# A four-layer graph network with routed experts on one core: the tables of places that order its engine programs, set anew

## The chip, the cores and the metric

The kernel runs on one core of one Trainium2 chip. The metric is the device time of one execution in microseconds (us), the median of several runs. Three runs of the kernel before gave 1852.02, 1858.64 and 1866.58 us, so its time is 1858.64 us. One more execution was recorded by the hardware profiler; every row below comes from that one.

## What is computed

The input is 64 graphs of 128 nodes with 128 features, and a 128x128 integer matrix of edge kinds for each. Four layers follow each other; each normalizes, mixes the nodes of a graph by a masked softmax, adds the result to x, normalizes again, sends each node through one or two of eight expert networks, and adds that. All of it is float32.

```python
def reference(x, adj, ...):
    x = x + gnn_0(layernorm(x), adj, ...)      # Q, K, V, softmax, two small dense steps with swish and layernorm
    x = x + ffn_0(layernorm(x), ...)           # top 2 of 8 experts, hidden 512, gelu
    x = x + gnn_1(layernorm(x), adj, ...)      # leaky scores, softmax, relu
    x = x + ffn_1(layernorm(x), ...)           # top 1, hidden 512, relu
    x = x + gnn_2(layernorm(x), adj, ...)      # source and target scores, softmax, relu
    x = x + ffn_2(layernorm(x), ...)           # top 2, hidden 512, relu
    x = x + gnn_3(layernorm(x), adj, ...)      # four score matrices, picked by adj == 1, 2, 3, 4
    x = x + ffn_3(layernorm(x), ...)           # top 2, hidden 256, gelu, experts added with weight 1
    return x

def ffn_0(x, Wg, bg, W1, b1, W2, b2):          # the others alike
    top_w, top_i = top_k(x @ Wg + bg, 2); w = one_hot(top_i) weighted by softmax(top_w)
    for e in range(8):
        out = out + w[:, e:e+1] * (gelu(x @ W1[e] + b1[e]) @ W2[e] + b2[e])
```

## The kernel before, in words

**Halves and sides.** The work is cut into halves of 8 graphs, eight to a layer: half h belongs to layer h // 8. A half's mixing needs only its own graphs. The experts are run on sides (`SIDE`, L44): halves 0-1, 2-4 and 5-7 of a layer, so 16, 24 and 24 graphs. In the last layer they are 16, 24 and 16 graphs, and its half 7 (h = 31) is not routed: all eight experts are computed for it, in 16 dense units. A side is written k.s here: 2.1 is the second side of the third layer.

**A half's steps.** On PE (TensorE) these are, with letters as used below:
- A: transposes of the normalized input (L681); B, C, D: products of the mixing; in the last layer S0 to S3: the four score products
- E: transposes of the softmax (L672), F: the product with it
- R: transposes of what is routed (`route_transpose_pe`, L295), L: the gate's logits (L303), K: the ranks of the chosen experts' rows (`route_rank_pe`, L329 to L332)

DVE (VectorE) does the residual (`residual_dve`, L598 to L614), the normalizations (`norm_dve`, L222 to L249), the choice of experts (L382 to L426), the rows' places (L441 to L477) and the plan of a side (`plan_dve`). ACT (ScalarE) evacuates and does the softmax's exponentials (L734) and the hidden activations (L1055). POOL (GpSimd) sends a half's rows into the experts' buffer by indirect DMAs (`route_pool`, L488: 16 for a half, 8 where one expert is taken) and gathers the results of the layer before (`gather_pool`, L506, as many).

**A side's tiles.** Sent rows are cut into tiles of 128 rows: 39, 55 and 55 in layers 0 and 2, 23, 31 and 31 in layer 1, and 39, 55 and 39 in the last. SP loads a tile's rows, PE transposes them in fours (L964), multiplies up (L974) and down (L986), DVE copies each tile's expert weights (L1100) and adds the bias (L1107), and SP stores four tiles at a time. A side can begin only when the last of its halves has been sent and its plan stands, and the gather of a half waits for the last four stores of its side in the layer before. Between two layers SP loads the next layer's experts (`load_experts`, L1850).

**What sets the order.** Nothing is scheduled at run time. Each engine runs one list in order, and that list is made by `Woven`, which takes, from several generators of steps, always the one with the smallest place:

```python
first = min(left, key=lambda p: p[:2])        # Woven.run
return self.h + x + float(np.interp(x, KNOTS, PACE[self.k]))   # Half.at
```

A step of half h has place h + x, bent by the layer's row of `PACE`. A side's tiles are spread evenly over its `WINDOWS` (in halves from the layer's begin), the experts' loads stand at `RELOAD`, the dense units over `DENSE_WINDOWS`, and the last gathers and residuals at `FINISH`. A smaller place on one engine says only that the instruction comes earlier in that engine's list: it still waits for its semaphores, and everything behind it in the list waits with it.

Of the kernel before, what the change touches and what calls it, by code (L numbers as in the profile page):

```python
# [104 lines left out]
class Half:  # L105
# [16 lines left out]
    def at(self, x):  # L122

        return self.h + x + float(np.interp(x, KNOTS, PACE[self.k]))

# [366 lines left out]
def gather_pool(g, S, T, R):  # L492


    k = T.k - 1
    side = SIDE[k][T.n]
    R.tiles.stored(g, S, k, side)
    g.wait_ge(S["placed"], STREAM[k] + side + 1)
    for u in T.us:
        if T.old:  # L500
            g.wait_ge(S["y_used"], T.block[u] - U)
        y = R.yin[u][:, 0:GB * TOPK[k] * P].rearrange("p (g c d) -> p g c d", g=GB, c=TOPK[k])
        for j in range(GB):
            for c in range(TOPK[k]):
                n = T.n * HG + (u - T.us[0]) * GB + j
                g.indirect_dma_start(y[:, j, c, :], None, R.ybuf[k % 2][side][0:TILES[k][side] * P, :],  # L506
                                     bass.IndirectOffsetOnAxis(ap=R.slot_y[:, c, n:n + 1], axis=0)).then_inc(S[f"y{u}"], 16)
# [8 lines left out]
def block_rows(ap, block):  # L516
# [2 lines left out]

WINDOWS = [[(5.363, 7.097), (7.381, 9.191), (10.834, 12.101)],
           [(5.204, 7.161), (7.471, 9.064), (10.258, 12.231)],
           [(5.257, 7.728), (7.75, 9.952), (10.028, 12.683)],
           [(5.301, 7.028), (7.498, 9.573), (9.74, 11.967)]]
RELOAD = [12.718, 12.526, 12.835]

KNOTS = np.arange(-1.75, 3.51, 0.25)
PACE = [[-0.204, -0.376, -0.342, -0.482, -0.651, 0.037, -0.174, -0.003, -0.024, -0.238, 0.014, -0.026, -0.069, -0.038, 0.014, -0.027, -0.048, 0.168, 0.179, 0.422, 14.598, 16.47],
# [3 lines left out]

DENSE_WINDOWS = [(36.388, 38.16)]

FINISH = [(31.395, 33.053), (32.823, 34.187), (34.487, 35.005), (37.411, 36.578), (38.292, 37.19), (39.751, 37.326), (41.739, 43.881), (48.238, 38.379)]


def load_x(s, S, T, R):
    for u in T.us:  # L540
        if T.old and T.h - 2 < HALVES:
            s.wait_ge(S["xT_ps"], T.block[u] - U)
            s.wait_ge(S["xb"], T.block[u] - U)
        elif T.old:
            s.wait_ge(S["y_used"], T.block[u] - U)
        if T.k:
            s.wait_ge(S[f"stored{u}"], T.loaded - 16 * (HALVES // 2))
        s.dma_start(R.xin[u], block_rows(R.xres if T.k else R.x_dram, T.dram(u))).then_inc(S[f"x{u}"], 16)
# [9 lines left out]
def loads_sync(s, S, T, R):  # L558
# [5 lines left out]
    elif not T.dense:  # L564
        yield FINISH[T.n][0] - 0.05
        load_x(s, S, T, R)
# [286 lines left out]
class Stream:  # L853


    def __init__(self, k, side, t0):
# [5 lines left out]
        self.qn = self.quads[-1] + 1  # L862
        self.start, self.end = (HALVES * k + at for at in WINDOWS[k][side])
        self.H, self.NC = HID[k], HID[k] // P
# [15 lines left out]
class Dense:  # L880


    def __init__(self, n):
        self.T, self.nth = Half(HALVES * (LAYERS - 1) + n), DENSE.index(n)
        self.units = range(self.nth * UG * E, (self.nth + 1) * UG * E)
        self.start, self.end = DENSE_WINDOWS[self.nth]
        self.H, self.NC = HID[-1], HID[-1] // P
# [865 lines left out]
class Finish(Mix):  # L1753

    def pool(self, g):
        if self.T.dense:
            return
        yield FINISH[self.T.n][0]
        gather_pool(g, self.S, self.T, self.R)
# [31 lines left out]
class Weights:  # L1791
# [64 lines left out]
    def sync(self, s, S):  # L1856
# [312 lines left out]
```

## Time and profile before

| | before |
|---|---|
| median of 3 runs | 1858.64 us (1852.02 to 1866.58) |
| the profiled execution | 1849.67 us |
| its span on the core | 1847.9 us |
| PE busy | 1568.4 us, 85% of the span |
| DVE, ACT, POOL busy | 1279.2, 1157.5, 1080.3 us |
| mean granted TensorE clock | 0.916 |

The span runs from the first to the last instruction; 1.8 us of the profiled execution lie around it. PE is the busiest engine. Since the kernel's engines work through lists in a fixed order, the rows to look at are those on which PE stands idle, and the stretches between the end of one side and the begin of the next, where no tile fills PE's time.

### The profile page before, as it was taken

Reading aid. Unit: us, or ns where it says so; the run is one execution under the profiler, and the core shown is the slowest. Engines: PE = TensorE matmul, PEld = TensorE weight load, DVE = VectorE, ACT = ScalarE, POOL = GpSimd, SP = SyncE. Lnnn points to the kernel's source line nnn. Section 1 sums busy time; section 2 is a strip of 40 time slices with the busy share of each in tenths; the row PEclk is TensorE's granted clock in tenths of the full one; section 3 lists DMA queues with packets and bytes.
Section 4 is the critical chain, followed back from the end, with each engine's and each line's share of the span. In section 5 each row is a group of like instructions: output and inputs, shape, how many; then the busy total and the mean of one; then the engine's idle time right before and its main releaser. Section 6 shows DMA issues by size and latency. Waiting matters only on the chain.

```text
span 1847.9 us, 42805 instructions
## 1 busy us (share of the span) xinstructions
PE 1568.4 (85%) x12116; PEld 1439.9 (78%) x12140; DVE 1279.2 (69%) x5208; ACT 1157.5 (63%) x3470; POOL 1080.3 (58%) x1012
## 2 busy tenths in 40 slices
PE   3666699899979998999779789899989977868898
PEld 3455589898858997879669688899989977768876
DVE  5788877867584557776867768655857677866544
ACT  2455577766747765667557557677767756757552
POOL 3146643473678227765577688646367437776675
PEclk8677799999979998999979889999989989979999
DMA  5311231332234327342332643343343254344553
GB/s 150 113 45 64 75 120 59 105 115 78 81 118 123 100 69 228 116 135 60 106 96 94 208 128 101 102 132 104 96 139 111 79 167 142 118 137 127 166 164 98
DMA packets 248136, 211.06 MB, mean 114 GB/s; under 512 B 37585, under 2 KB 202082, under 8 KB 247906
## 3 DMA queue, kind: packets, MB, share of 16 engines
q1 hardware_dynamic: 208738, 130.67, 23.9%
q0 software_dynamic: 27648, 56.68, 10.1%
q10 hardware_dynamic: 11520, 20.98, 3.1%
q8 instruction: 104, 1.70, 0.4%
q14 instruction: 126, 1.03, 0.2%
HBM read 117.23 MB, written 90.96 MB: 113 GB/s over the span
## 4 chain that ended last, share of the span: by engine, by line
PE 59%; ACT 10%; DVE 10%; POOL 8%; issue 7%; DMA 3%; SPq 1%; ACTq 1%; DVEq 0%; POOLq 0%
PE hid L974 18%; PE xy L986 17%; PE ps L705 9%; POOL sb_yin L506 5%; ACT sb_x_hT L1055 3%; POOL routed_rows L488 3%; PE xy L964 2%; ACT sb_pr L734 2%; PE ps L681 2%; PE ps L690 2%; PE ps L303 2%; PE xy L1029 2%; PE hid L1016 2%; DVE sb_stats L222 1%; DVE sb_xw L614 1%
## 5 line engine op out<-in xcount | busy, mean ns | idle before, releaser
L1055 ACT ACTIVATE sb_x_hT<-hid,sb_wall 128x128 f32<-128x128 f32 x1798 | 522.8, 378 | 316.5 <-PE hid L974 311.7
L488 POOL DMA_INDIRECT routed_rows<-sb_send,sb_slot x432 | 445.9, 1032 | 320.2 <-DVE sb_slot L477 194.6
L506 POOL DMA_INDIRECT sb_yin<-expert_rows,sb_slot_y x432 | 426.6, 987 | 223.3 <-issue 128.0
L986 PE MATMUL xy<-sb_wall,sb_x_hT 128*128 x3596 | 504.4, 281 | 36.8 <-ACT sb_x_xT L1048 18.5
L974 PE MATMUL hid<-sb_x_xT,sb_x_w 128*128 128x128 f32 x3596 | 504.0, 281 | 20.7 <-DVE sb_x_w L1100 12.8
L986 PEld LDWEIGHTS xy<-sb_wall,sb_x_hT 128*128 128x128 f32 x3596 | 446.7, 193 | 56.0 <-issue 54.2
L974 PEld LDWEIGHTS hid<-sb_x_xT,sb_x_w 128*128 128x128 f32 x3596 | 457.7, 197 | 30.0 <-issue 18.0
L1100 DVE COPY sb_x_w<-sb_wall 128x512 f32 (+1 forms) x516 | 217.7, 427 | 295.3 <-PE hid L974 275.0
L1107 DVE TENSOR_TENSOR sb_x_y<-xy,sb_b 128x128 f32<-128x128 f32 x516 | 114.1, 281 | 72.5 <-PE xy L986 69.6
L681 PE MATMUL ps<-sb_const,sb_xn 128*128 128x128 f32 x384 | 62.9, 311 | 88.9 <-DVE sb_xn L249 78.7
L681 PEld LDWEIGHTS ps<-sb_const,sb_xn 128*128 128x128 f32 x384 | 49.9, 159 | 94.9 <-DVE sb_xn L249 62.0
L964 PE MATMUL xy<-sb_const,sb_x_row 128*128 128x128 f32 x516 | 85.9, 292 | 37.7 <-DMA sb_x_row<-routed_rows 37.7
L1048 ACT ACTIVATE sb_x_xT<-xy 128x512 f32<-128x512 f32 (+1 forms) x132 | 79.9, 606 | 59.8 <-PE xy L964 59.6
L715 ACT ACTIVATE sb_tT<-ps 128x512 f32<-128x512 f32 x160 | 90.5, 611 | 23.8 <-PE ps L681 16.5
L581 POOL TENSOR_SCALAR sb_mask<-sb_adj 128x512 bf16<-128x512 int32 x48 | 74.4, 1567 | 50.2 <-DMA sb_adj<-adj 49.8
L1242 POOL TENSOR_TENSOR sb_sc<-sb_sc,sb_lnf_w 128x512 f32<-128x512 f32 x16 | 20.5, 1294 | 137.5 <-DVE sb_sc L249 129.4
L964 PEld LDWEIGHTS xy<-sb_const,sb_x_row 128*128 128x128 f32 x516 | 66.4, 153 | 40.0 <-issue 38.0
L222 DVE BATCH_NORM_STATS2 sb_stats<-sb_xw 128x6 f32<-128x128 f32 x448 | 93.1, 275 | 0.1
L734 ACT ACTIVATE sb_pr<-sb_sc,sb_softmax 128x128 f32<-128x128 f32 x192 | 74.4, 405 | 5.9 <-DVE sb_softmax L726 5.8
L672 PE MATMUL ps<-sb_const,sb_pr 128*128 128x128 f32 x256 | 49.6, 331 | 31.6 <-ACT sb_pr L734 31.2
L303 PEld LDWEIGHTS ps<-sb_gate,sb_tT 128*128 128x128 f32 x512 | 66.2, 209 | 5.9 <-ACT sb_tT L344 5.8
L303 PE MATMUL ps<-sb_gate,sb_tT 128*128 128x8 f32 x512 | 66.6, 266 | 3.8 <-ACT sb_tT L344 3.8
(263 smaller groups left out, 2637.9 us busy)
## 6 DMA issues: line engine op xcount, KB each, us to landing
sb_x_row<-routed_rows SPq DMA_DIRECT2D x516, 64.0 KB
expert_rows<-sb_x_y SPq DMA_DIRECT2D x120, 256.0 KB
sb_adj<-adj SPq DMA_DIRECT2D x64, 256.0 KB, 3.4
residual<-sb_xw ACTq DMA_DIRECT2D x64, 256.0 KB, 2.2
sb_xin<-residual SPq DMA_DIRECT2D x62, 256.0 KB, 2.7
sb_wall<-F_w SPq DMA_DIRECT2D x48, 256.0 KB
routed_rows<-sb_pad SPq DMA_DIRECT2D x120, 64.0 KB, 1.6
routed_rows<-sb_send,sb_slot POOLq DMA_INDIRECT x432
```

Source lines behind the costliest of these rows:

```text
L222: last = v.bn_stats(st[:, j, :], tile)
L303: last = pe.matmul(R.ps[u][:, g * E:(g + 1) * E], R.tT[u][:, g * P:(g + 1) * P], R.wg[T.k], start=True, stop=True)
L488: g.indirect_dma_start(R.xbuf[T.side], bass.IndirectOffsetOnAxis(ap=R.slot[:, c, n:n + 1], axis=0), R.send[u][:, j, :], None).then_inc(S[f ...
L506: g.indirect_dma_start(y[:, j, c, :], None, R.ybuf[k % 2][side][0:TILES[k][side] * P, :], bass.IndirectOffsetOnAxis(ap=R.slot_y[:, c, n:n ...
L681: last = pe.transpose(R.ps[u][:, g * P:(g + 1) * P], src[u][:, g * P:(g + 1) * P], R.ident)
L705: last = pe.matmul(ps[:, c], lhs[u][:, c], b, start=(row is None and (hide is None or g == 0)), stop=(hide is None and (row is None or g = ...
L964: last = pe.transpose(X.xy[(q + 1) % 2][:, i * P:(i + 1) * P], X.row[q % 4][:, i, :], R.ident)
L974: last = pe.matmul(X.hid[n % 2][:, cs], X.w[n % 3][:, cs], X.xT[q % 2][:, t:t + P], start=True, stop=True)
L986: last = pe.matmul(y, X.hT[n % 2][:, c * P:(c + 1) * P], R.wall[:, bass.ds(e * Y.WB + (Y.H + c * P), P)], start=(c == 0), stop=(c == Y.NC ...
L1055: last = a.activation(X.hT[n % 2][:, cs], X.hid[n % 2][:, cs], func, bias=R.wall[:, bass.ds(e * Y.WB + (Y.WC + c), 1)])
L1100: v.tensor_copy(X.w[n % 3][:, 0:Y.H], R.wall[:, bass.ds(e * Y.WB, Y.H)]).then_inc(S["w"], Y.up(n))
L1107: last = v.tensor_tensor(X.y[q % 2][:, i, :], X.xy[q % 2][:, i * P:(i + 1) * P], R.b2[:, bass.ds(e[(QUAD * q + i) % IDS] * P, P)], ALU.add)
```

## The change

Only the tables of places change. Of each a line or two:

```diff
-WINDOWS = [[(5.363, 7.097), (7.381, 9.191), (10.834, 12.101)],
+WINDOWS = [[(5.464, 7.002), (7.399, 8.974), (10.677, 11.944)],
...
-           [(5.301, 7.028), (7.498, 9.573), (9.74, 11.967)]]
-RELOAD = [12.718, 12.526, 12.835]
+           [(5.393, 7.205), (8.077, 9.391), (11.316, 12.456)]]
+RELOAD = [12.583, 12.657, 13.285]
...
-        [-0.042, -0.205, -0.339, 0.743, 0.78, 0.597, 0.402, 0.221, 0.229, 0.411, 0.178, 0.115, 0.152, 0.07, 0.161, 0.122, 0.248, 0.03, 0.235, 0.435, 10.829, 18.151]]
+        [-0.125, 0.805, 0.831, 0.804, 0.613, 0.771, 0.586, 0.378, 0.557, 0.496, 0.289, 0.132, 0.185, 0.082, 0.321, 0.128, -0.011, 0.048, 0.393, 1.459, 13.172, 16.227]]
...
-DENSE_WINDOWS = [(36.388, 38.16)]
+DENSE_WINDOWS = [(36.65, 38.056)]
...
-FINISH = [(31.395, 33.053), (32.823, 34.187), (34.487, 35.005), (37.411, 36.578), (38.292, 37.19), (39.751, 37.326), (41.739, 43.881), (48.238, 38.379)]
+FINISH = [(31.758, 33.101), (33.026, 35.053), (35.588, 35.982), (35.913, 36.641), (37.939, 36.907), (41.109, 37.406), (44.177, 42.368), (43.19, 40.497)]
```

Every engine keeps its instructions, except that ACT has 26 instead of 24 table loads, since two more turns between exponentials and activations lie in its list. What moves is shown at three places.

**End of side 0.1, on PE and POOL.** On PE, L672 is E of half 8 and L974 with L986 are tiles of side 0.1; L681 is A of half 9. Before:

```order
L986 MATMUL xy<-sb_wall,sb_x_hT 128x128
L672 MATMUL ps<-sb_const,sb_pr 128x128 x8
L974 MATMUL hid<-sb_x_xT,sb_x_w 128x128 x4
L986 ISA
L986 MATMUL xy<-sb_wall,sb_x_hT 128x128
```

And now:

```order
L986 MATMUL xy<-sb_wall,sb_x_hT 128x128
L672 MATMUL ps<-sb_const,sb_pr 128x128 x8
L705 MATMUL ps<-sb_v,sb_tT 128x128 x8
L681 MATMUL ps<-sb_const,sb_xn 128x128 x8
L701 MATMUL ps<-sb_wb_parts,sb_ones_b 128x512
L705 MATMUL ps<-sb_ww,sb_tT 128x128 x4
```

The last two tiles of side 0.1 stood behind E of half 8; now every tile of the side stands ahead of it, and E is followed by F (L705 of sb_v) and half 9. On POOL this is the whole difference of its list, around the gathers (L506) and sends (L488) of these halves and the last steps of layer 0's mixing (L1242, L1246):

```order
 L581 TENSOR_SCALAR sb_mask<-sb_adj 128x512 x2
+L506 DMA sb_yin<-expert_rows,sb_slot_y 128x128 x16
 L1242 TENSOR_TENSOR sb_sc<-sb_sc,sb_lnf_w 128x512 x2
 L1246 TENSOR_TENSOR sb_xw<-sb_xw,sb_sc 128x512 x2
-L506 DMA sb_yin<-expert_rows,sb_slot_y 128x128 x16
 L488 DMA routed_rows<-sb_send,sb_slot 26624x128 x16
 L581 TENSOR_SCALAR sb_mask<-sb_adj 128x512 x2
+L506 DMA sb_yin<-expert_rows,sb_slot_y 128x128 x16
```

The gathers of halves 8 and 9 move ahead of the last mixing steps of halves 6 and 7. Everywhere else POOL's list is as it was.

**Ahead of side 2.2, on PE.** L329 is the first product of K of half 23, the last half of the side; the tiles are those of side 2.1. Before, K stood after tile 45 of the side's 55, with this behind it:

```order
L329 MATMUL ps<-sb_chosen,sb_tri_b 128x64
L330 MATMUL ps<-sb_before_b,sb_ones_b 128x64
...
L335 MATMUL ps<-sb_before_b,sb_ones_b 128x8
L337 MATMUL ps<-sb_chosen,sb_ones_b 128x8 x8
L974 MATMUL hid<-sb_x_xT,sb_x_w 128x128 x4
L986 ISA
```

Now, after tile 42, with the transposes of the next four tiles' rows right behind it:

```order
L329 MATMUL ps<-sb_chosen,sb_tri_b 128x64
L330 MATMUL ps<-sb_before_b,sb_ones_b 128x64
...
L335 MATMUL ps<-sb_before_b,sb_ones_b 128x8
L337 MATMUL ps<-sb_chosen,sb_ones_b 128x8 x8
L974 MATMUL hid<-sb_x_xT,sb_x_w 128x128 x4
L964 MATMUL xy<-sb_const,sb_x_row 128x128 x4
```

Three tiles more lie between K and the begin of side 2.2, and R and L of half 24, which stood behind the begin, now stand ahead of it.

**Begin of side 3.1, on PE.** L672 and L705 of sb_xn are E and F of half 30; the first L964 is the begin of side 3.1. Before:

```order
L672 MATMUL ps<-sb_const,sb_pr 128x128 x8
L705 MATMUL ps<-sb_xn,sb_tT 128x128 x8
L964 MATMUL xy<-sb_const,sb_x_row 128x128 x4
L974 MATMUL hid<-sb_x_xT,sb_x_w 128x128 x2
L964 MATMUL xy<-sb_const,sb_x_row 128x128 x4
```

And now:

```order
L672 MATMUL ps<-sb_const,sb_pr 128x128 x8
L705 MATMUL ps<-sb_xn,sb_tT 128x128 x8
L329 MATMUL ps<-sb_chosen,sb_tri_b 128x64
L330 MATMUL ps<-sb_before_b,sb_ones_b 128x64
...
L681 MATMUL ps<-sb_const,sb_xn 128x128 x8
L705 MATMUL ps<-sb_tT,sb_q 128x128 x8
L705 MATMUL ps<-sb_tT,sb_k 128x128 x8
L705 MATMUL ps<-sb_tT,sb_q 128x128 x8
L964 MATMUL xy<-sb_const,sb_x_row 128x128 x4
```

K of half 29, A of half 31 and its score products S0 to S2, which stood behind the begin of the side among its tiles, now stand ahead of it.

## Rows read from the trace of the kernel before

**Rows 1.** The page, engines: busy us, share of the span, instructions.

```profile
PE 1568.4 (85%) x12116; PEld 1439.9 (78%) x12140; DVE 1279.2 (69%) x5208; ACT 1157.5 (63%) x3470; POOL 1080.3 (58%) x1012
```

**Rows 2.** Waits of PE, whole span: total us, times, longest.

```profile
PE ps L681 <- DVE sb_xn L249: 78.7, 14, 11.9
PE xy L964 <- DMA sb_x_row<-routed_rows: 37.7, 8, 9.6
PE ps L672 <- ACT sb_pr L734: 31.2, 36, 3.6
```

**Rows 3.** Windows: length, PE, PEld, DVE, ACT, POOL busy us, granted clock, DMA.

```profile
508.70:559.60 50.90, 37.52 (x194) 27.80 (x195) 42.06 (x182) 23.41 (x54) 37.12 (x36) 0.73 0.37 115
900.60:943.60 43.00, 22.90 (x145) 20.25 (x144) 32.26 (x132) 17.05 (x53) 31.72 (x27) 0.68 0.30 94
1039.30:1076.90 37.60, 21.14 (x108) 18.03 (x108) 25.83 (x103) 15.65 (x48) 25.21 (x22) 0.68 0.72 215
1311.00:1344.60 33.60, 25.05 (x231) 24.29 (x229) 24.91 (x101) 21.08 (x60) 21.48 (x21) 0.92 0.37 116
1496.20:1632.70 136.50, 100.35 (x739) 92.49 (x737) 105.47 (x438) 82.11 (x225) 101.33 (x101) 0.88 0.47 140
...
1732.80:1841.40 108.60, 103.60 (x671) 83.38 (x671) 48.17 (x156) 51.35 (x120) 76.20 (x79) 0.97 0.48 144
```

**Rows 4.** Page's costliest groups, one line: busy us, mean ns, idle before.

```profile
L974 PE MATMUL hid<-sb_x_xT,sb_x_w 128*128 128x128 f32 x3596 | 504.0, 281 | 20.7 <-DVE sb_x_w L1100 12.8
```

**Rows 5.** Timeline of PE near 0.1's end: start, length, [idle before].

```profile
531.77 1.11 PE L672 MATMUL ps<-sb_const,sb_pr 128*128 128x128 f32 x4 [0.88 <-ACT sb_pr L734]
...
544.91 1.94 PE L681 MATMUL ps<-sb_const,sb_xn 128*128 128x128 f32 x8 [7.38 <-DVE sb_xn L249]
```

**Rows 6.** Groups of POOL, 500 to 560 us: busy, mean ns, idle before.

```profile
L506 POOL DMA_INDIRECT sb_yin<-expert_rows,sb_slot_y x18 | 18.3, 1017 | 17.6 <-DMA expert_rows<-sb_x_y 12.5 <-issue 5.0
```

**Rows 7.** Timeline of PE, first row transposes of 1.1, 1.2, 2.0, 2.2, 3.1.

```profile
808.66 0.63 PE L964 MATMUL xy<-sb_const,sb_x_row 128*128 128x128 f32 x4 [2.36 <-DMA sb_x_row<-routed_rows]
...
943.59 0.66 PE L964 MATMUL xy<-sb_const,sb_x_row 128*128 128x128 f32 x2 [8.98 <-DMA sb_x_row<-routed_rows]
...
1075.00 1.09 PE L964 MATMUL xy<-sb_const,sb_x_row 128*128 128x128 f32 x4 [4.88 <-DMA sb_x_row<-routed_rows]
...
1344.63 1.09 PE L964 MATMUL xy<-sb_const,sb_x_row 128*128 128x128 f32 x4 [7.82 <-DMA sb_x_row<-routed_rows]
...
1632.73 1.09 PE L964 MATMUL xy<-sb_const,sb_x_row 128*128 128x128 f32 x4 [9.63 <-DMA sb_x_row<-routed_rows]
```

**Rows 8.** Timeline of PE between sides 1.1 and 1.2.

```profile
908.38 1.94 PE L681 MATMUL ps<-sb_const,sb_xn 128*128 128x128 f32 x8 [4.28 <-DVE sb_xn L249]
...
920.47 1.07 PE L295 MATMUL ps<-sb_const,sb_send 128*128 128x128 f32 x8 [2.66 <-DVE sb_send L249]
...
925.12 1.12 PE L672 MATMUL ps<-sb_const,sb_pr 128*128 128x128 f32 x4 [3.58 <-ACT sb_pr L734]
```

**Rows 9.** Timeline of PE, K of half 23.

```profile
1310.96 0.19 PE L329 MATMUL ps<-sb_chosen,sb_tri_b 128*128 128x64 bf16 x1
```

**Rows 10.** Timeline of POOL, first and last send of half 23.

```profile
1317.02 1.72 POOL L488 DMA_INDIRECT routed_rows<-sb_send,sb_slot  x1 [24.91 <-DVE sb_slot L477]
...
1338.11 0.97 POOL L488 DMA_INDIRECT routed_rows<-sb_send,sb_slot  x1 [0.30 <-issue]
```

**Rows 11.** Groups of POOL, 1490 to 1635 us.

```profile
L506 POOL DMA_INDIRECT sb_yin<-expert_rows,sb_slot_y x55 | 53.5, 974 | 51.1 <-DMA expert_rows<-sb_x_y 34.9 <-issue 16.2
L488 POOL DMA_INDIRECT routed_rows<-sb_send,sb_slot x48 | 50.1, 1044 | 14.6 <-issue 14.6
```

**Rows 12.** Timeline of DVE, residual of half 31, its first group.

```profile
1617.81 2.19 DVE L614 SCALAR_TENSOR_TENSOR sb_xw<-sb_yin,sb_wts,sb_xin 128x128 f32<-128x128 f32 x8
```

**Rows 13.** Timeline of PE, S2 of half 31.

```profile
1661.65 1.95 PE L705 MATMUL ps<-sb_tT,sb_q 128*128 128x128 f32 x16
```

**Rows 14.** Groups of ACT, table loads ahead of exponentials: busy, mean, idle before.

```profile
L734 ACT ACT_TABLE_LOAD x6 | 7.7, 1283 | 0.1
```

More of the change, by code:

```diff
@@ L518, in block_rows @@
     return ap[block:block + 1, :, :].rearrange("b p c -> p (b c)")
-WINDOWS = [[(5.363, 7.097), (7.381, 9.191), (10.834, 12.101)],
-           [(5.204, 7.161), (7.471, 9.064), (10.258, 12.231)],
-           [(5.257, 7.728), (7.75, 9.952), (10.028, 12.683)],
-           [(5.301, 7.028), (7.498, 9.573), (9.74, 11.967)]]
-RELOAD = [12.718, 12.526, 12.835]
-KNOTS = np.arange(-1.75, 3.51, 0.25)
-PACE = [[-0.204, -0.376, -0.342, -0.482, -0.651, 0.037, -0.174, -0.003, -0.024, -0.238, 0.014, -0.026, -0.069, -0.038, 0.014, -0.027, -0.048, 0.168, 0.179, 0.422, 14.598, 16.47],
[3 rows of a table removed]
-DENSE_WINDOWS = [(36.388, 38.16)]
-FINISH = [(31.395, 33.053), (32.823, 34.187), (34.487, 35.005), (37.411, 36.578), (38.292, 37.19), (39.751, 37.326), (41.739, 43.881), (48.238, 38.379)]
+WINDOWS = [[(5.464, 7.002), (7.399, 8.974), (10.677, 11.944)],
+           [(4.989, 7.567), (7.701, 8.756), (10.174, 12.156)],
+           [(5.182, 7.648), (7.767, 10.102), (10.139, 12.922)],
+           [(5.393, 7.205), (8.077, 9.391), (11.316, 12.456)]]
+RELOAD = [12.583, 12.657, 13.285]
+KNOTS = np.arange(-1.75, 3.51, 0.25)
+PACE = [[-0.237, -0.404, -0.115, -0.015, -0.115, -0.176, -0.241, -0.083, -0.05, -0.23, -0.06, -0.062, -0.063, 0.076, -0.019, -0.114, 0.203, 0.078, 0.065, 0.516, 6.15, 10.141],
[3 rows of a table added]
+DENSE_WINDOWS = [(36.65, 38.056)]
+FINISH = [(31.758, 33.101), (33.026, 35.053), (35.588, 35.982), (35.913, 36.641), (37.939, 36.907), (41.109, 37.406), (44.177, 42.368), (43.19, 40.497)]
 def load_x(s, S, T, R):
```

4 rows, old and new, of the table PACE are left out of this document.

## The prediction, made before the changed kernel ran

> **What bounds the kernel now.** The profiled execution took 1849.67 us, its span 1847.9; the sum below is made against that execution, which lies 9.0 us (0.5%) under the median of 1858.64, and its difference is then carried to the median. About 1% (18.6 us) is what a measurement of this kernel tells from no change.
>
> I read the engines' busy times first [rows 1]. PE works 1568.4 us and is 85% of the span, so a new order, which leaves the work as it is, can give back no more than the 279.5 us in which PE stands idle. Then PE's waits [rows 2], to see what these are. The largest, 78.7 us in 14 waits, is A, the first step of a half, for its normalized input. Next, 37.7 us in only 8 waits, is the first row transpose of a side, which stands until the last half's rows have been sent and loaded. E for the softmax has 31.2 us in 36 waits. Then the windows between the end of a side (or the K that its successor needs) and the begin of the next [rows 3]: PE stands for 13.4, 20.1, 16.5, 8.6 and 36.2 us in the first five, 94.6 us in all, and its granted clock is 0.73, 0.68 and 0.68 in the first three, where no tile fills it. The sixth, behind the begin of side 3.2, has 5.0 us of idle time in 108.6: there PE is the end, and new places of dense units, last gathers and residuals change nothing that PE does not already hide. I cost them at 0; if a last residual came late, what is at stake is those 5.0 us.
>
> The duration that most terms use is a tile's work: 3596 records at L974 take 504.0 us [rows 4], 0.140 each. A tile of hidden 512 has eight at L974 and eight at L986, taken at the same price: 2.24 us. One of hidden 256 has half: 1.12 us.
>
> **Side 0.1 to 0.2.** Two tiles that stood behind E of half 8, which waits for its softmax [rows 5], now stand ahead of it: 2 x 2.24 = 4.5 us of PE work that the side's last store no longer waits for. That store is on the path: POOL waited 12.5 us for it before the gather of half 10 [rows 6]. Behind it on POOL stand, in this order still, the sixteen gathers and half 7's sixteen sends, about 1.3 us each (1017 ns and the issue between), and then the begin of 0.2. PE's own wait in that stretch is 7.38 us at A of half 10 [rows 5], longer than 4.5. So -4.5. The bounds are 0 (the gathers of 8 and 9, moved forward, are done before; but the mixing steps behind them may now be late) and -7.4.
>
> **Sides 1.0 to 1.2.** The begin of 1.1 gets more PE work ahead of it, which fills its wait of 2.36 us [rows 7]: -2. Then 1.1's tiles stand closer together, so the last store comes 6.2 us of PE work earlier. The path from there was store, the gather of half 18, its products on POOL, half 15's eight sends, begin of 1.2. PE waits 8.98 us at that begin [rows 7], and 4.28, 2.66 and 3.58 us at A, R and E of halves 16 and 17 on the way [rows 8]. But K of half 14 now stands later by about as much as the tiles are earlier, and its sends stand ahead of the gather on POOL. I take about half: -3.4, with bounds 0 and -9.0. Together -5.4.
>
> **Side 1.2 to 2.0.** The rows of 2.0 were loaded on SP behind a half's x, which waits for that half's residual; now they stand right behind the experts' load. The wait is 4.88 us [rows 7], and after it only the experts' load binds. -3, bounds 0 and -4.9. The begins of 1.0 and 3.0 keep their order and are bound by that load: 0. At 2.1 -0.5.
>
> **Side 2.1 to 2.2.** K of half 23 ran at 1310.96 [rows 9], its sends began 6.1 us later, after POOL had stood 24.91 us for their places, and ended at 1339.1 [rows 10]; 2.2 began at 1344.63 after a wait of 7.82 [rows 7]. K now stands three tiles earlier, 6.7 us. All 7.82 could go; but DVE, which works out the places, has one or two more of the tiles' weight copies ahead of them, and these wait for PE. -5, bounds 0 and -7.8.
>
> **Side 3.0 to 3.1.** POOL goes from one gather or send straight to the next until 3.1 begins: 53.5 + 50.1 us busy, the issue between, and 34.9 us of waiting for stores, nearly all of it one wait that ends as the window begins [rows 11]. Its list there is unchanged, so 3.1 cannot begin much before 1632.73 whatever PE does. What PE can do is fill the hole of 9.63 us [rows 7]. The change puts K of half 29, A of half 31 and S0 to S2 there: with A at 1.94 [rows 5] and each S at 1.95 [rows 13], 7.8 us. Yet these need the residual of half 31, which began on DVE at 1617.81 [rows 12]: two groups of 2.2 us, then statistics, normalization, and the places of half 29 in the same list. By the count of those DVE rows the input stands at about 1634; A, an evacuation, and three score steps take it to about 1645. All of 3.1 now stands behind that: it begins about 12 us late and has 7.8 us less to do afterwards. **+4**, with bounds -7.8 (the input is there in time) and +21 (below).
>
> **Elsewhere.** In the stretches full of tiles the exponentials get more tiles for cover, which takes some hundred ns off E's waits here and there; I leave it out. The two more table loads cost 1283 ns each [rows 14]: 2.6 us of ACT's time, of which I take half on the path, +1.3. The Trainium skill, ScalarE: Activation LUTs, "What ACT_TABLE_LOAD costs", has the same 1283 ns but adds a drain of 1380 ns for each switch of sets; by that the two are 5.3 us, and the term +2.6. The rows show 0.1 us idle ahead of six loads, so they do not bear the drain out there.
>
> **Sum:** -4.5 - 5.4 - 3 - 0.5 - 5 + 4 + 1.3 = -13.1 us, so 1836.6 for an execution like the profiled one and **1845.5** against the median: faster by 0.7%, which stays within 1%.
>
> **Rivals.**
>
> 1. *The gaps close in full.* Then 7.4 at 0.2, 2.4 + 9.0 at 1.1 and 1.2, 4.9 at 2.0, 7.8 at 2.2 and 7.8 at 3.1 give 39.3; less 1.3 and what a gap's next limit takes, say a fifth, 30 us: 1828. For it: each of those waits is of PE and stands alone, with one releaser. Against: in the third and fifth window it is a load and POOL that bind, and they stay.
> 2. *POOL's list binds every gap.* It changed by one pair of moves. If sends and gathers, not stores and K, set the begins of 0.2, 1.2 and 2.2, the first three terms go: about -0.5 - 3 + 4 + 1.3, so 1860, no change. For it: POOL is busy 37.1 of 50.9 and 31.7 of 43.0 us in the first two windows [rows 3]. Against: it waited 12.5 and 24.91 us there before it began [rows 6, 10]. The Trainium skill, SBUF — State Buffer, "two separate sides", says that a DMA issued by POOL cannot write its descriptors while DVE copies float32 within the buffer, so that about 620 ns become 3100. By that the copies that DVE now has beside half 23's sends could give back about 2.5 us each. The first send took 1.72 us and the last 0.97 [rows 10], and 48 of the last layer 1044 ns in the mean [rows 11], beside such copies: mostly not borne out.
> 3. *Half 31 holds up side 3.1.* Before, S2 of half 31 began 43.8 us after the residual [rows 12, 13], with tiles between. If DVE's and ACT's steps need as much without them, S2 ends at 1663.6, and 3.1 begins at about 1665: +32 late, less 7.8 filled and less 3 that the sends behind it gain by the earlier K: +21 for this term, and with it 1862. That is slower than the median; if the chains in layers 1 and 2 gain nothing either, 1876. It decides from a begin of 3.1 about 28 us late (13.1 + 4 + 7.8 + 3), near 1661: from there it eats the other gains. For it: the whole side stands behind a step that is one half ahead of it. Against: of the 43.8 us, most was PE's tiles and copies paced by them.
>
> **Numbers.** Forecast 0.47, its own range 1834 to 1856; rival 1 0.26; rival 2 0.14; rival 3 0.13. Faster by over 1% is below 1840: rival 1 and a quarter of the forecast, 0.38. Slower by over 1% is above 1877: half of rival 3, and what I have not seen in lists that moved in thousands of places, 0.11. Within 1%: 0.51. The range reaches from rival 1 with a little of the clock that shorter gaps may give back to between rival 3's two ends: 1823 to 1868.
>
> **What will show it.** In the profile after: the first row transposes of 0.2, 1.2 and 2.2 earlier against the one before by about 4.5, 5.4 and 5 us, with waits of PE that are shorter by that; the long wait of POOL ahead of half 23's sends shorter by 5; side 3.1's first transposes without a wait of their own, but S0 to S2 of half 31 ahead of them with waits for DVE, ending near 1645 less what was gained before; from the begin of 3.2 the same 108 us. The forecast is wrong if the begins keep their distances (rival 2), if 3.1 begins later than 28 us late (rival 3), or if the waits at A over the whole span, 78.7, fall by more than 20 us, which would be a gain outside the gaps that I have not priced.

## The result and the profile after

The changed kernel takes 1837.87 us (median of 4 runs, 1837.0 to 1840.4) against 1858.99 for the kernel before (1852.02 to 1866.58); the ratio is 0.9902, 95% interval [0.9874, 0.9931]. It is faster by 1.0%, 12.8 to 23.4 us of 1859. Forecast were 13.1 us, within 1%, and 1845.5: the direction is met, the size roughly, and the change lies on the border of that 1%.

The two profiled executions lie closer together: 1840.40 against 1849.67, spans 1838.6 and 1847.9. The kernel before had been profiled in an execution faster than any of its timed runs. So of the gain the two traces show 9.3 us, and a sum of single steps read from them cannot be expected to give more.

First the page of the changed kernel, engines, to set beside [rows 1]:

```profile
PE 1567.2 (85%) x12116; PEld 1436.3 (78%) x12140; DVE 1283.2 (70%) x5208; ACT 1159.6 (63%) x3472; POOL 1096.8 (60%) x1012
```

The instructions are the same in number, but for the two table loads. POOL is busy 16.5 us longer with its 1012; why was not found. PE's idle time is 1838.6 - 1567.2 = 271.4 us against 279.5, so nearly all that the traces differ by is waiting of PE. Its waits over the whole span, to set beside [rows 2] (total us, times, longest):

```profile
PE ps L681 <- DVE sb_xn L249: 85.6, 16, 13.0
PE ps L672 <- ACT sb_pr L734: 24.0, 32, 2.7
PE xy L964 <- DMA sb_x_row<-routed_rows: 23.7, 9, 9.6
...
PE hid L974 <- DVE sb_x_w L1100: 18.7, 6, 9.5
```

The waits at the first row transposes of a side fell from 37.7 to 23.7 us and those at E from 31.2 to 24.0. Those at A rose by 6.9 and those for a tile's weights from 12.8 to 18.7. The order fills the holes at the begins of sides, and part of what it wins returns at other steps: the wait of 4.88 us at the first row transposes of 2.0, for example, is gone, and 9.46 us of waiting stand at its first product instead.

Next the windows from the end of a side, or the K that the next side needs, to the next begin, chosen by the same events as [rows 3] (length, PE, PEld, DVE, ACT, POOL busy, clock, DMA):

```profile
509.50:562.60 53.10, 39.18 (x203) 29.56 (x204) 43.15 (x194) 27.30 (x73) 42.64 (x40) 0.74 0.40 123
894.70:940.80 46.10, 30.00 (x180) 25.41 (x180) 39.93 (x131) 22.84 (x69) 33.77 (x28) 0.78 0.28 87
1027.60:1067.90 40.30, 20.65 (x130) 18.00 (x129) 28.23 (x110) 16.99 (x52) 33.56 (x29) 0.74 0.78 241
1301.70:1338.60 36.90, 33.78 (x305) 32.84 (x306) 31.47 (x127) 27.39 (x83) 19.97 (x19) 0.98 0.37 114
1485.90:1626.10 140.20, 107.56 (x804) 98.77 (x802) 115.71 (x476) 92.99 (x249) 104.92 (x102) 0.87 0.48 141
1712.50:1725.20 12.70, 2.91 (x24) 2.31 (x22) 7.14 (x22) 1.06 (x2) 6.76 (x7) 0.64 0.55 158
1725.20:1832.40 107.20, 104.29 (x671) 84.40 (x671) 46.68 (x151) 51.40 (x120) 70.48 (x73) 0.96 0.47 137
```

None of the five windows ahead of a begin that have their rows in [rows 3] got shorter. Four of them got fuller: PE works 30.0 us instead of 22.9 between 1.1 and 1.2, 33.8 instead of 25.1 ahead of 2.2, 107.6 instead of 100.4 ahead of 3.1; only ahead of 2.0 it is 20.7 instead of 21.1. What has been done there is missing among the tiles behind the begin. That is why the begin of a side alone is a bad measure, and why the following table has the ends too. Its times are those of the first product at L974 of a side, and of the end of its last at L986:

| side | first product before, after | last before, after |
|---|---|---|
| 0.1 | 364.1, 373.3 (+9.2) | 508.7, 509.5 (+0.9) |
| 0.2 | 561.0, 564.0 (+3.0) | 689.2, 693.5 (+4.3) |
| 1.0 | 724.5, 729.0 (+4.5) | 799.6, 814.5 (+14.9) |
| 1.1 | 810.1, 824.8 (+14.7) | 900.6, 894.7 (-6.0) |
| 1.2 | 945.4, 942.4 (-3.1) | 1039.3, 1027.6 (-11.8) |
| 2.0 | 1076.9, 1068.0 (-8.8) | 1188.8, 1172.8 (-16.0) |
| 2.1 | 1196.0, 1186.0 (-10.0) | 1329.7, 1329.5 (-0.2) |
| 2.2 | 1346.5, 1340.9 (-5.6) | 1496.2, 1485.9 (-10.3) |
| 3.0 | 1527.5, 1510.7 (-16.8) | 1605.6, 1595.7 (-9.9) |
| 3.1 | 1634.6, 1627.5 (-7.1) | 1727.1, 1712.5 (-14.7) |
| 3.2 | 1734.7, 1727.1 (-7.6) | 1783.4, 1776.1 (-7.3) |

The first row transposes on PE, to set beside [rows 7] (2.0 has its wait at the first product now, for the weight copies on DVE):

```profile
940.84 0.75 PE L964 MATMUL xy<-sb_const,sb_x_row 128*128 128x128 f32 x4 [2.02 <-DMA sb_x_row<-routed_rows]
...
1068.03 2.05 PE L974 MATMUL hid<-sb_x_xT,sb_x_w 128*128 128x128 f32 x8 [9.46 <-DVE sb_x_w L1100]
...
1338.62 1.08 PE L964 MATMUL xy<-sb_const,sb_x_row 128*128 128x128 f32 x4 [1.43 <-DMA sb_x_row<-routed_rows]
...
1626.13 0.63 PE L964 MATMUL xy<-sb_const,sb_x_row 128*128 128x128 f32 x4 [1.83 <-DMA sb_x_row<-routed_rows]
...
1725.24 1.09 PE L964 MATMUL xy<-sb_const,sb_x_row 128*128 128x128 f32 x4 [9.60 <-DMA sb_x_row<-routed_rows]
```

8.98, 4.88, 7.82 and 9.63 us were before what is now 2.02, 9.46 (at the product), 1.43 and 1.83. The last row is new: 3.2 began after a wait of 2.5 us and now begins after one of 9.60.

### The profile page after: what moved, and what is told of

Same layout as the page of the kernel before. It is cut to its first block, busy times and chain, and to the rows that moved or that the text cites. A ratio compares the mean times of both kernels' runs of the same rounds, so it can differ in the third digit from the quotient of the medians.

```text
span 1838.6 us, 42801 instructions
## 1 busy us (share of the span) xinstructions
PE 1567.2 (85%) x12116; PEld 1436.3 (78%) x12140; DVE 1283.2 (70%) x5208; ACT 1159.6 (63%) x3472; POOL 1096.8 (60%) x1012
## 4 chain that ended last, share of the span: by engine, by line
PE 49%; POOL 18%; DVE 10%; issue 10%; ACT 8%; DMA 3%; SPq 1%; ACTq 1%; DVEq 0%; POOLq 0%
PE hid L974 15%; PE xy L986 15%; POOL routed_rows L488 10%; PE ps L705 8%; POOL sb_yin L506 6%; ACT sb_x_hT L1055 3%; DVE sb_stats L222 2%; PE xy L964 2%; PE ps L681 2%; ACT sb_pr L734 2%; PE xy L1029 2%; PE ps L690 2%; PE hid L1016 2%; DMA sb_yin<-expert_rows,sb_slot_y 1%; DVE sb_xn L249 1%
## 5 line engine op out<-in xcount | busy, mean ns | idle before, releaser
L488 POOL DMA_INDIRECT routed_rows<-sb_send,sb_slot x432 | 455.9, 1055 | 281.7 <-DVE sb_slot L477 155.7
L506 POOL DMA_INDIRECT sb_yin<-expert_rows,sb_slot_y x432 | 435.3, 1008 | 207.8 <-issue 127.7
L986 PE MATMUL xy<-sb_wall,sb_x_hT 128*128 x3596 | 508.0, 282 | 37.0 <-ACT sb_x_hT L1055 18.7
L974 PE MATMUL hid<-sb_x_xT,sb_x_w 128*128 128x128 f32 x3596 | 504.8, 282 | 26.6 <-DVE sb_x_w L1100 18.7
L986 PEld LDWEIGHTS xy<-sb_wall,sb_x_hT 128*128 128x128 f32 x3596 | 449.2, 194 | 57.5 <-issue 55.9
L974 PEld LDWEIGHTS hid<-sb_x_xT,sb_x_w 128*128 128x128 f32 x3596 | 457.2, 197 | 35.9 <-issue 20.8
L681 PE MATMUL ps<-sb_const,sb_xn 128*128 128x128 f32 x384 | 63.4, 316 | 88.9 <-DVE sb_xn L249 85.6
L681 PEld LDWEIGHTS ps<-sb_const,sb_xn 128*128 128x128 f32 x384 | 51.5, 163 | 94.2 <-DVE sb_xn L249 67.8
L1242 POOL TENSOR_TENSOR sb_sc<-sb_sc,sb_lnf_w 128x512 f32<-128x512 f32 x16 | 24.2, 1519 | 145.1 <-DVE sb_sc L249 129.7
L964 PE MATMUL xy<-sb_const,sb_x_row 128*128 128x128 f32 x516 | 83.8, 287 | 23.8 <-DMA sb_x_row<-routed_rows 23.7
L964 PEld LDWEIGHTS xy<-sb_const,sb_x_row 128*128 128x128 f32 x516 | 64.6, 149 | 26.1 <-issue 25.3
L672 PE MATMUL ps<-sb_const,sb_pr 128*128 128x128 f32 x256 | 50.2, 338 | 24.5 <-ACT sb_pr L734 24.0
L303 PEld LDWEIGHTS ps<-sb_gate,sb_tT 128*128 128x128 f32 x512 | 61.5, 196 | 6.1 <-ACT sb_tT L344 5.9
L303 PE MATMUL ps<-sb_gate,sb_tT 128*128 128x8 f32 x512 | 62.7, 258 | 2.8 <-ACT sb_tT L344 2.8
```

The lines of the kernel that those rows point to most:

```text
L303: last = pe.matmul(R.ps[u][:, g * E:(g + 1) * E], R.tT[u][:, g * P:(g + 1) * P], R.wg[T.k], start=True, stop=True)
L488: g.indirect_dma_start(R.xbuf[T.side], bass.IndirectOffsetOnAxis(ap=R.slot[:, c, n:n + 1], axis=0), R.send[u][:, j, :], None).then_inc(S[f ...
L681: last = pe.transpose(R.ps[u][:, g * P:(g + 1) * P], src[u][:, g * P:(g + 1) * P], R.ident)
L964: last = pe.transpose(X.xy[(q + 1) % 2][:, i * P:(i + 1) * P], X.row[q % 4][:, i, :], R.ident)
L974: last = pe.matmul(X.hid[n % 2][:, cs], X.w[n % 3][:, cs], X.xT[q % 2][:, t:t + P], start=True, stop=True)
L986: last = pe.matmul(y, X.hT[n % 2][:, c * P:(c + 1) * P], R.wall[:, bass.ds(e * Y.WB + (Y.H + c * P), P)], start=(c == 0), stop=(c == Y.NC ...
```

## The experiments

All ratios are to the kernel before, with their 95% intervals; the changed kernel's is 0.9902 [0.9874, 0.9931].

**One layer's places at a time.** If each layer's rows of the tables carried their own part of the gain, they could be put in singly. Three kernels take the new row of `WINDOWS`, `PACE` and `RELOAD` for one layer:

```diff
-WINDOWS = [[(5.363, 7.097), (7.381, 9.191), (10.834, 12.101)],
+WINDOWS = [[(5.464, 7.002), (7.399, 8.974), (10.677, 11.944)],
...
-RELOAD = [12.718, 12.526, 12.835]
+RELOAD = [12.583, 12.526, 12.835]
...
```

> Only the first layer's places are the new ones (its windows, pace and the load of the next experts). Theory of shares: each layer's places cost or save what the two traces show in that layer's own stretch; from the begin to the first product of side 1.0 the changed kernel lost 4.5 us (724.5 against 729.0), so this is 4 to 5 us slower than before. Rival, give and take: a begin that comes earlier or later is evened out at the next begin that POOL or the experts' load binds, so no layer alone moves the end by more than 3 us.

> Only the second layer's places are the new ones. Shares: between the first products of sides 1.0 and 2.0 the changed kernel gained 13.3 us (352.4 against 339.0), so this is about 13 us faster than before. Rival, give and take: within 3 us of before.

> Only the third layer's places are the new ones. Shares: from the first product of side 2.0 to the end of side 2.2, whose stores release POOL's six batches, the changed kernel gained 1.5 us, and to the first product of side 3.0 it gained 8.0, of which POOL's batches keep all but 1.5: 1 to 3 us faster than before. Rival, that the experts' load for the last layer counts: 8 us faster.

Measured: 1.0078 [1.0041, 1.0115], 1.0133 [1.0095, 1.0170] and 1.0163 [1.0118, 1.0209]. Each of these layers alone makes the kernel slower, by 14, 25 and 30 us of 1855. Both views fall. The largest losses stand at the borders of the layers: with the second layer's places alone, side 0.2 takes from 569.1 to 715.5 us instead of 561.0 to 689.2. PE has hardly more to do there (1086 records of products against 1056), but it waits 10.4 us for weight copies of DVE, which it did not wait for before, and its granted clock is 0.94 instead of 1.00. That the new places of halves 8 and on, which fall among the tiles of the old window of 0.2, make these copies late is likely but not shown. With the third layer's, the worst is one wait ahead of side 3.0, on PE:

```profile
1569.63 1.09 PE L964 MATMUL xy<-sb_const,sb_x_row 128*128 128x128 f32 x4 [25.61 <-issue]
```

The last layer's places alone were not tried.

**Pairs and threes of layers.** The same exchange with layers 2 and 3 new, with 1 to 3 new, and with 0 and 1 new:

```diff
-           [(5.301, 7.028), (7.498, 9.573), (9.74, 11.967)]]
-RELOAD = [12.718, 12.526, 12.835]
+           [(5.393, 7.205), (8.077, 9.391), (11.316, 12.456)]]
+RELOAD = [12.718, 12.526, 13.285]
...
```

> The places of the third and the last layer, of the dense units and of the last gathers are the new ones; the first two layers keep the old. Shares: what the last layer loses (from 3.0's first product to the end +7.9 us) takes back what the third gained (8.0), so 0 against before, within 2 us. Rival, that the new begin of side 3.1, with half 31's steps ahead of it, costs nothing: 4 us or more faster than the kernel with the third layer's places alone.

> The changed kernel with the old places of the first layer alone. Shares: the changed kernel lost about 4 us there, so this is 4 us faster than the changed kernel, near 1834 on a chip where that takes 1838. Rival, tables that fit only each other: the old places of half 7 and the new ones of half 8 block each other as they did with one layer exchanged, and this is 10 us or more slower than the changed kernel.

> The new places of the first two layers with the old ones of the last two. If what the two pairs of layers give adds up (the last two alone gave 0.9981), this is at 0.992, 14 us faster than before. Rival, that the old places of half 15 and the new ones of half 16 are needed together as at the other borders: slower than before by 10 us or more.

Measured: 0.9981 [0.9959, 1.0003], 1.0011 [0.9984, 1.0038] and 1.0063 [1.0030, 1.0095]. The first does not decide: 1851.8 against 1854.7 us, between 7.6 less and 0.6 more, is compatible with the expectation (0, within 2 us), but the rival's sign has come true as well, since the kernel is 35 us faster than the one with the third layer's places alone (1887.2). (The 7.9 us in the expectation are 7.5 by the two traces.) The other two go the rival's way: with the old first layer under the new rest side 0.2 takes 151 us instead of 130, and the gain is gone; with the new first two layers under the old last two the kernel is 12 us slower (its interval reaches from 5.6 to 17.6) where the sum of the pairs asked for 14 us less. Old and new tables could not be mixed layer by layer here, and the gain cannot be divided among layers.

**The two tiles of side 0.1**, the forecast's first term by itself, in the kernel before:

```diff
-WINDOWS = [[(5.363, 7.097), (7.381, 9.191), (10.834, 12.101)],
+WINDOWS = [[(5.363, 7.097), (7.381, 9.1), (10.834, 12.101)],
```

> The kernel before, with one number changed: the window of side 0.1 ends at 9.1 instead of 9.191, so that its last two tiles stand ahead of E of half 8; POOL's list stays. The forecast's first term: the side's last store, on which POOL waited 12.5 us, comes 4.5 us earlier and so does the begin of side 0.2, 4 to 5 us faster at the end. Rival: those tiles were the cover of half 8's softmax or of half 6's sends, so POOL is not released earlier and nothing is gained, 0 to 1 us.

Measured: 1.0024 [1.0001, 1.0047], 10 runs, slower by 0 to 9 us. POOL's groups between 500 and 560 us:

```profile
L506 POOL DMA_INDIRECT sb_yin<-expert_rows,sb_slot_y x16 | 16.1, 1003 | 17.9 <-DMA expert_rows<-sb_x_y 13.4 <-issue 4.6
```

POOL waits 13.4 us for the store, not 8, and the side's last product ends at 510.1 instead of 508.7, though the side began 1.5 us earlier. With the tiles closer together PE has waits of 0.9 to 1.8 us at mixing steps and tiles among them that it had not had, 4.8 us in four of them; E of half 8 had waited 2.5 us between the tiles, so the side takes 2.9 us longer.

**The pad writes of side 3.2.** The new wait of 9.60 us has its cause on SP. The changed kernel's list there, and times (start, length, count):

```profile
1699.61 14.10 SPq L1161 DMA_DIRECT2D expert_rows<-sb_x_y  x4
1714.46 3.98 SPq L848 DMA_DIRECT2D routed_rows<-sb_pad  x8
1720.20 3.83 SPq L1155 DMA_DIRECT2D sb_x_row<-routed_rows  x6
```

L1161 are stores of side 3.1, the last of which waits for the side's end. The eight pad writes of the plan (L848) stand behind it, and the row loads wait until these have landed. Before, the pads stood ahead of the last three stores. One step moved, in `plan_sync`:

```diff
-    yield T.at(2.9)
+    yield T.at(2.9 if T.h != 30 else 2.7)
```

> The changed kernel with one step of SP moved: the eight pad writes of side 3.2 stand five stores ahead of the end of side 3.1 instead of behind its last store. If the new wait of 9.6 us at the begin of side 3.2 comes from these writes (issued at 1714.5, landed at about 1720, and only then the row loads), it falls to about 2.5 as before and the kernel is 6 to 7 us faster than the changed one. Rival, that the sends of half 30 or the plan end last there: 0 to 1 us.

Measured: 0.9859 [0.9821, 0.9896]; 1829.9 us. On SP:

```profile
1687.04 3.96 SPq L848 DMA_DIRECT2D routed_rows<-sb_pad  x8
1691.04 19.55 SPq L1161 DMA_DIRECT2D expert_rows<-sb_x_y  x5
1711.33 4.32 SPq L1155 DMA_DIRECT2D sb_x_row<-routed_rows  x8
```

The loads follow the last store at once. PE's wait at the begin is 2.38 us, and between the end of 3.1 and the begin of 3.2 lie 5.5 instead of 12.7 us, the 7 expected. The median is 0.43% lower, 8 us, though the two intervals overlap. The traces are clearer: from the end of 3.1 to the end of the span two traces of the changed kernel take 126.1 and 126.0 us and this one 121.5. A part of the wait comes back at the next step, the weights:

```profile
1714.92 1.09 PE L964 MATMUL xy<-sb_const,sb_x_row 128*128 128x128 f32 x4 [2.38 <-DMA sb_x_row<-routed_rows]
1718.98 1.19 PE L974 MATMUL hid<-sb_x_xT,sb_x_w 128*128 128x128 f32 x4 [2.97 <-DVE sb_x_w L1100]
```

**Half 31's scores behind the begin of side 3.1**, the forecast's term of +4, undone in the changed kernel:

```diff
-        return self.h + x + float(np.interp(x, KNOTS, PACE[self.k]))
+        return self.h + x + float(np.interp(x, KNOTS, PACE[self.k])) + (0.15 if self.h == 31 or (self.h == 30 and x > 1.5) else 0.0)
```

> The changed kernel with half 31 and the routing of half 30 put 0.15 later: A of half 31 stays ahead of side 3.1, S0 to S3 stand among its first tiles again, K of half 30 moves from tile 19 to tile 26. The forecast's term for side 3.1, that steps ahead of the begin hold it up by 12 us and cost 4 net: 3.1 begins several us earlier and the kernel is 2 to 4 us faster than the changed one. Rival, that half 31's steps fill a hole which POOL sets anyway: 3.1 begins 1 to 2 us earlier, three score steps (5.9 us) go back among the tiles, and the kernel is 3 to 5 us slower than the changed one.

Measured: 0.9951 [0.9926, 0.9975], 0.5% or 9 us slower than the changed kernel; the two intervals still touch. On PE:

```profile
1611.55 1.94 PE L681 MATMUL ps<-sb_const,sb_xn 128*128 128x128 f32 x8 [13.74 <-DVE sb_xn L249]
1618.54 1.09 PE L964 MATMUL xy<-sb_const,sb_x_row 128*128 128x128 f32 x4 [5.04 <-DMA sb_x_row<-routed_rows]
```

Side 3.0 had begun 7.0 us earlier than in the changed kernel's trace, although up to there the lists of PE, DVE, ACT and POOL are the same, and 3.1 begins 7.1 earlier: it gains nothing by having the scores out of its way, since its rows land no sooner. PE stands 13.74 + 5.04 us, and side 3.1 takes 93.9 us, where five traces with the scores ahead of it have 82.7 to 85.0. K of half 30, which the edit moves too, is not where the time goes: from the end of 3.1 to the first product of 3.2 lie 14.2 us, and 14.6 in the changed kernel. The rival's mechanism is right, and its price of 3 to 5 us was too low.

**The weights ahead of the residual, and the changed kernel again.** On top of the early pads one place of `FINISH`:

```diff
-FINISH = [(31.758, 33.101), (33.026, 35.053), (35.588, 35.982), ...]
+FINISH = [(31.758, 33.101), (33.026, 35.33), (35.588, 35.982), ...]
```

> The changed kernel with the pad writes of side 3.2 ahead of the end of side 3.1, and with a residual of the final stage moved from ahead of the first weight copies of side 3.2 to behind them (one place of FINISH, 35.053 to 35.33). With the pads alone PE waited 2.97 us for those copies; if these follow the residual's 2.6 us on DVE only because of the order, this is 2 to 3 us faster than the kernel with the pads alone, about 11 faster than the changed one. Rival: the residual that is later now delays the end, 0.

> The changed kernel itself, beside the three below. Both views of the gain expect about 18 us less than before (0.9902).

Measured: 0.9869 [0.9825, 0.9913], 1829.7 us, beside 0.9898 [0.9859, 0.9937], 1835.5 us, for the changed kernel on the same chip. The wait is gone:

```profile
1715.97 1.22 PE L974 MATMUL hid<-sb_x_xT,sb_x_w 128*128 128x128 f32 x4 [0.77 <-ACT sb_x_xT L1048]
```

Against the pads alone no difference can be seen in the times. In the stretch from the end of 3.1 to the end of the span it can: 118.7 us here, 121.5 with the pads alone. Both versions beat the changed kernel in the median; that either beats it by more than the spread is not shown by the intervals, and for both edits that stretch shows it.

**The first halves.** On top of both edits, the old pace of the first layer for its halves 0 to 3:

```diff
-        return self.h + x + float(np.interp(x, KNOTS, PACE[self.k]))
+        return self.h + x + float(np.interp(x, KNOTS, OLD_PACE_0 if self.h < 4 else PACE[self.k]))
```

> The kernel with both of these edits, and with the old pace of the first layer for its halves 0 to 3 alone. The changed kernel began its first side 3.6 us later than before and the second 9.5 us later. If the places of these four halves cause it and nothing later evens it out, this is 4 us or more faster than the kernel with the two edits. Rival, that POOL's sends and gathers between sides 0.1 and 0.2 take it back: within 2 us.

Measured: 0.9886 [0.9854, 0.9918], not faster. Side 0.0 began at 246.5 us, later still than 242.2 without the edit. What makes the first two sides of the changed kernel begin late was not found; going back to the old pace of these halves alone does not undo it. With all of the first layer's old places side 0.0 began at 236.6.

## Why the prediction was right, and which of its steps were not

The direction came true and the size roughly (0.7% forecast, 1.0% measured). The place where the gain was to come from, the waits at the begins of sides, is right in part: the waits at first row transposes fell by 14.0 us in the traces, against terms of -18.4 at such begins, but 5.9 us of that came back as waits for weights. Single terms missed on both sides, so that the sum of -13.1 came near the result is partly luck.

One pair of traces is a weak witness for a term of a few microseconds. Several of the kernels above have, in one stretch, the same lists on PE, DVE, ACT and POOL as the kernel before, or as the changed one. The table sets all their traces side by side (us; the number of traces in parentheses; from first product to first product where nothing else is said):

| stretch | forecast | old order | new order |
|---|---|---|---|
| begin to 1.0 | -4.5 | 718.7 to 724.5 (3) | 729.0 to 732.6 (5) |
| 1.0 to 1.2 | -5.4 | 218.0 to 220.9 (3) | 212.5 to 216.4 (6) |
| 1.2 to 2.0 | -3 | 131.2 to 132.0 (3) | 124.4 to 126.1 (6) |
| 2.0 to 2.1 | -0.5 | 119.1 to 120.6 (5) | 114.5 to 117.9 (6) |
| 2.1 to the end of 2.2 | -5 | 300.2 to 302.9 (5) | 294.7 to 300.0 (6) |
| end of 2.2 to 3.0 | 0 | 31.2 to 32.3 (5) | 24.8 to 25.6 (6) |
| end of 2.2 to the end of 3.1 | +4 | 230.9 to 237.4 (5) | 225.1 to 226.6 (5) |
| end of 3.1 to the end | 0 | 119.6 to 121.2 (6) | 126.0 to 126.1 (2) |

(The stretch ahead of 3.0 is a part of the one below it.) So the new order gains in every stretch from 1.0 to the end of 3.1, and loses ahead of 1.0 and behind 3.1. Point by point:

1. **Side 0.1 to 0.2, -4.5: wrong.** 0.2 begins 3.0 us later. Two steps failed. The side's end does not come earlier (509.5 us against 508.7), and the side's last store is not what POOL waits for. Before, the gather followed the end of the side by 3.8 us; now it follows by 4.5, because POOL gets there no sooner:

```profile
488.65 1.03 POOL L488 DMA_INDIRECT routed_rows<-sb_send,sb_slot  x1 [8.87 <-DVE sb_slot L477]
510.88 2.99 POOL L581 TENSOR_SCALAR sb_mask<-sb_adj 128x512 bf16<-128x512 int32 x2
514.04 1.06 POOL L506 DMA_INDIRECT sb_yin<-expert_rows,sb_slot_y  x1 [0.17 <-issue]
```

   The sends of half 6 wait 8.87 us for their places, begin at 488.65 (475.6 before) and end at 510.9, and the gather of half 10 follows without a wait. This is rival 2 at one place: from these sends on, POOL's list binds. By itself the moved pair of tiles gave nothing either.

2. **Sides 1.0 to 1.2, -5.4: size about right.** From the first product of 1.0 to that of 1.2 the change is -7.6 us (-4.5 with the second trace of the changed kernel), and the wait of 8.98 is 2.02. Where the working had half of the way blocked by K of half 14, its sends were indeed 8.6 us later (889.3 against 880.7), and the gather followed them without a wait.

3. **Side 1.2 to 2.0, -3: right sign, wrong limit.** -5.7 from first product to first product. The row transposes come without a wait now, as the term had it, but the experts' load does not bind after them: its last transfer was issued at 1043.06 us and landed 8.1 us later. PE's wait of 9.46 us is for weight copies, which on DVE stand behind a half's residual (L598), and that waits for POOL:

```profile
1062.34 3.16 DVE L1549 COPY_PREDICATED sb_yin<-sb_yin,sb_clip 128x512 f32<-128x512 uint8 x5 [1.79 <-POOL sb_yin L1535]
1065.39 1.28 DVE L598 TENSOR_TENSOR sb_xw<-sb_xin,sb_yin 128x512 f32<-128x512 f32 x2
1067.46 1.15 DVE L1100 COPY sb_x_w<-sb_wall 128x512 f32 x3 [0.79 <-DVE sb_xw L598]
```

   The failed step is "after it only the experts' load binds": the residual still binds, by another list. The gap from the end of 1.2 to 2.0 even grew by 2.9 us (40.5 against 37.5); the gain is that side 1.2 takes 85.2 us from first product to last instead of 93.9, which the term did not name.

4. **Side 2.1 to 2.2, -5: wrong as a begin, nearer at the side's end.** The wait fell from 7.82 to 1.43 us, but 2.2 begins only 6.0 us earlier where 2.1 had begun 10.5 earlier. The term took the wait's fall for a gain; it was work put there, 8.7 us more of PE, and it came back behind the begin: side 2.2 takes 145.0 instead of 149.8 us. To the end of 2.2 this pair of traces shows nothing (300.0 against 300.2); over all traces of the table the stretch is shorter, 297.6 us in the mean instead of 301.4. POOL's wait ahead of half 23's sends, which was to be shorter by 5 us, is 26.26 instead of 24.91. The risk named beside the term was real and larger. DVE from K's total to the places, before:

```profile
1312.48 0.17 DVE L438 COPY sb_total<-ps 128x8 f32<-128x8 f32 x1
...
1316.59 0.15 DVE L477 CAST sb_slot<-sb_r 128x8 int32<-128x8 f32 x1
```

   And in the changed kernel:

```profile
1303.54 0.17 DVE L438 COPY sb_total<-ps 128x8 f32<-128x8 f32 x1
...
1311.16 0.15 DVE L477 CAST sb_slot<-sb_r 128x8 int32<-128x8 f32 x1
```

   4.1 us became 7.6, with four weight copies between them instead of two.

5. **Sides 3.0 and 3.1, 0 and +4: both wrong.** The begin of 3.0 was said to keep its order and to be bound by the load. In the kernel before it was not the load: DVE's first weight copy at 1526.85 stood behind a residual that had waited 5.47 us for gathered rows. The new list of DVE puts the copies ahead of the residual, and only now they wait for the load. Before:

```profile
1522.48 1.14 DVE L614 SCALAR_TENSOR_TENSOR sb_xw<-sb_yin,sb_wts,sb_xin 128x128 f32<-128x128 f32 x4 [5.47 <-DMA sb_yin<-expert_rows,sb_slot_y]
...
1526.85 0.94 DVE L1100 COPY sb_x_w<-sb_wall 128x256 f32 x3 [0.62 <-issue]
```

   And in the changed kernel:

```profile
1508.66 0.76 DVE L1100 COPY sb_x_w<-sb_wall 128x256 f32 x3 [4.20 <-DMA sb_b<-F_b]
```

   So 3.0 begins 6.5 us earlier after the end of 2.2. That gives nothing by itself, since 3.1 waits for POOL, which starts from the end of 2.2.

   At 3.1 the sign was wrong. From the end of 3.0 to the end of 3.1 the changed kernel takes 116.8 us instead of 121.5, -4.7, and putting the scores back costs 9 us. The step that failed is the start of the chain: I took half 31's residual at 1617.81 from [rows 12], where it stood behind other work of DVE. In the new list:

```profile
1600.63 2.19 DVE L614 SCALAR_TENSOR_TENSOR sb_xw<-sb_yin,sb_wts,sb_xin 128x128 f32<-128x128 f32 x8
```

   17.2 us earlier, of which POOL's earlier gathers give 8.4 and DVE's order the rest. From there the durations were about right: A 13.2 us after it (16 assumed), the begin 12.3 after A (11 assumed). Counted from the last of half 28's sends on POOL, 3.1 begins 7.4 us later instead of 6.0: 1.4 late and not 12, while the side itself is 7.6 us shorter, as the term's 7.8 had it. So rival 1's price for this place, 7.8 us of work in the hole, is nearer. Rival 3's point of decision was never near.

6. **Side 3.2, costed at 0: wrong by 7 us.** The prediction looked at PE's, DVE's and POOL's lists at that begin and not at SP's, on which the pads had come to stand behind the store that ends last. To the end of the span 5.3 us of it are left (126.1 against 120.8). The sum was 8.7 us too high at 3.1 and 5 to 7 too low here; the two errors partly cancel, which is luck.

7. **Two table loads, +1.3: not tested.** They are there (3472 instructions of ACT instead of 3470); what they cost can't be told from these traces.

8. **Rival 1, 1828 us,** had the mechanism of the holes right at 3.1, not at 0.2 and 2.2. That the kernel with the pads moved is near its number, 1829.9, does not bear it out.

9. **Rival 2, 1860 us,** had the time wrong and more of the mechanism right than the forecast. In both kernels the first row transposes of 0.2, 1.2 and 2.2 come 5.5 to 6.1 us after the end of POOL's last send for that side. What it missed is that POOL's list itself comes earlier when its waits shrink: over the span those for places fell from 194.6 to 155.7 us and those for stores from 90.2 to 76.5.

## What to carry to other kernels

Where work is constant, cost a new order by the waits that it takes from the busiest engine over the whole program, and follow each side to its end: a begin that comes earlier by work put behind it gains nothing. For every moved begin, read the lists of all engines and queues that feed it, the one that copies weights and the one that issues DMAs too; pad writes of four microseconds behind the wrong store cost seven at the next begin. Tables that were set together may only work together: here half of them were no better than none, or worse. And put several traces beside each other before you believe a difference of a few microseconds.

## What the hardware showed beside that

The spread of the kernel before goes with the granted clock, under identical lists: in its 25 runs on one chip the slowest (1863.52 us) had a mean clock of 0.910 and the fastest (1846.34) one of 0.919. Up to 503 us the kernel with new places in layers 2 and 3 has the same instructions in the same order on PE, DVE, ACT and POOL. Windows at the begin of side 0.1, in the kernel before:

```profile
361.00:380.00 19.00, 16.24 (x119) 15.81 (x119) 9.10 (x26) 11.67 (x34) 6.92 (x6) 0.86 0.36 106
...
420.00:440.00 20.00, 16.33 (x123) 15.24 (x122) 12.11 (x58) 12.86 (x35) 2.48 (x2) 0.91 0.11 32
```

And in that kernel:

```profile
361.00:380.00 19.00, 16.25 (x141) 15.61 (x140) 10.88 (x35) 14.08 (x42) 8.57 (x8) 1.00 0.41 120
...
420.00:440.00 20.00, 19.15 (x161) 17.89 (x160) 14.08 (x74) 14.59 (x42) 2.26 (x2) 1.00 0.26 80
```

1.00 is the upper of the clock's two levels, 2.4 GHz; 0.86 and 0.91 are mixes with the lower, 1.2 GHz. In the first window PE had waited the same in both, 2.0 and 0.8 us, and yet one execution ran for a while at the lower level and the other did not. Ahead of the drop in the second window it had waited 3.17 us; in the execution without a drop the wait there was 1.78. The end of side 0.1 differs by 6.0 us (508.7 and 502.7). So a difference of a few microseconds between two traces, and with it most single terms above, is within what one list does by itself. The two traces of the changed kernel differ from each other by up to 6.4 us at the begins and ends of sides and by 0.9 at the end of the span.
